# Contraction of two slots at a time, the norm's shift on ScalarE, one output buffer and a ring of nine in a selective-scan kernel

### What does this kernel compute?

```python
xr, gate = split(x @ W_in.T, 2); xr = xr + t_emb[:, None, :]
xc = silu(causal_depthwise_conv4(xr) + b_conv)
xn = (xc - xc.mean(-1)) / sqrt(xc.var(-1) + 1e-5) * ln_g + ln_b
Bm, Cm, dt = split(xn @ W_xproj.T, 3)
dt = tanh(dt @ W_dt.T + b_dt) * 0.01
Ad = 1.0 + dt * (-tanh(A_log))
Bd = Bm * minimum(norm(xn), 1.0)
def step(h, (ad, bd, xt, ct)):                 # 1024 steps in order
    h = clip(h * ad[:, :, None] + bd[:, :, None] * xt[:, None, :], -10, 10)
    return h, einsum('bd,bdh->bh', ct, h)
y = scan(step) + D * xn
out = x + (y * silu(gate)) @ W_out.T
```

### Which lines change?

The contraction of slots 2m-2 and 2m-1 is done together at t = 8m, where each slot had its own place at every fourth step. The ring has 9 tiles and is indexed by the global step; VectorE waits for the first slot of a pair ahead of the step that follows t = 8m. `select` is at t = 17 (it was at 16), `to_channels(1)` at t = 19 (18), and two parts of the gate projection are placed elsewhere. The one-column product `shift` is an activation of ScalarE in place of a VectorE operation. `decays` stands behind `rows_out`. The output tile is single and is stored in the same chunk in which it is made.

```diff
--- before
+++ after
@@ -21,7 +21,7 @@
 NG = T // GRP
 SLOTS = T // 4
 PAIRS = T // 2
-RING = 8
+RING = 9
 XB = 4
 SPLIT = 3
 JROWS = 8
@@ -39,7 +39,7 @@
 
 
 XR0_AT, XR1_AT, OUT_AT = (5, 6, 7, 8), (14, 15, 16, 17), (10, 11, 12, 14, 18, 19, 20, 22)
-GATE0_AT, GATE1_AT = (23, 24, 26, 27), (28, 30, 31, 31)
+GATE0_AT, GATE1_AT = (23, 25, 26, 27), (28, 29, 30, 31)
 
 V_BCONV, V_G, V_B, V_D, V_TEMB, V_ALL = TAPS, TAPS + 1, TAPS + 2, TAPS + 3, TAPS + 4, TAPS + 4 + B
 
@@ -157,7 +157,7 @@
         y_sum = sb("y_sum", [P, 32, GRP])
         yg = sb("yg", [P, NT * B, T])
         x_res = sb("x_res", [P, DM])
-        o_sb = [sb(f"o_sb{i}", [P, DM]) for i in range(2)]
+        o_sb = sb("o_sb", [P, DM])
 
         xb = [ps(f"xb{i}") for i in range(XB)]
         y_ps = ps("y_ps")
@@ -387,11 +387,11 @@
                     return v if isinstance(v, int) else sp.snap(v)
 
                 k1, k2, pairs = val(k - 1), val(k + 2), val(k * PAIRS + 1)
-                stored_before = val((k - 2) * DMA)
+                stored_before, k0 = val((k - 1) * DMA), val(k)
                 by_h = [val(k * 2 + (3 + h)) for h in range(2)]
                 by_third = [val(k * 3 + (5 + h)) for h in range(2)]
                 turned = val(job_a(k, A_XT) + 1) if front1 else None
-                at_back, at_prev, at_next = val((k - 2) * T), val((k - 1) * T), val((k + 4) * T)
+                at_prev, at_next = val((k - 1) * T), val((k + 4) * T)
                 if front2b:
                     if has(k, 0, NCH):
                         sp.wait_ge(x_bc, pairs)
@@ -407,21 +407,19 @@
                     if has(k, 2, NCH):
                         sp.wait_ge(out_ready, k1)
                     sp.dma_start(x_res[:, :], x[:, bass.ds(at_prev, T), :]).then_inc(res_loaded, DMA)
-                if has(k, 2, NCH):
-                    if has(k, 3, NCH):
-                        sp.wait_ge(stored, stored_before)
-                    sp.dma_start(out[:, bass.ds(at_back, T), :], o_sb[kp][:, :]).then_inc(stored, DMA)
                 if has(k, -3, NCH - 5):
                     sp.wait_ge(a_full, turned)
                     sp.dma_start(x_in[:, :], x[:, bass.ds(at_next, T), :]).then_inc(x_loaded, DMA)
+                if has(k, 1, NCH):
+                    if has(k, 2, NCH):
+                        sp.wait_ge(stored, stored_before)
+                    sp.wait_ge(out_ready, k0)
+                    sp.dma_start(out[:, bass.ds(at_prev, T), :], o_sb[:, :]).then_inc(stored, DMA)
                 if at(k, -3):
                     for dst, src in ((w_in_s[:, :, DI:2 * DI], w_in_rows[:, :, DI:2 * DI]), (w_out_s[:, :, :], w_out)):
                         sp.dma_start(dst, src).then_inc(late_loaded, DMA)
 
             chunks(sp, one)
-            sp.wait_ge(stored, DMA * (NCH - 1))
-            sp.wait_ge(out_ready, NCH)
-            sp.dma_start(out[:, S - T:S, :], o_sb[(NCH - 1) % 2][:, :]).then_inc(stored, DMA)
             sp.wait_ge(stored, DMA * NCH)
 
 
@@ -477,7 +475,7 @@
                 for c in range(4):
                     t = 4 * slot + c
                     s = 4 * r + c
-                    mm = pe.matmul(y_ps[32 * c:32 * c + 32, :], cw[grp][:, 32 * s:32 * s + 32], g[:, t % RING, :],
+                    mm = pe.matmul(y_ps[32 * c:32 * c + 32, :], cw[grp][:, 32 * s:32 * s + 32], g[:, (k * T + t) % RING, :],
                                    start=(r == 0), stop=(r == 3), tile_position=(0, 32 * c))
                 mm.then_inc(y_batch, 1)
 
@@ -661,8 +659,10 @@
                             pe.wait_ge(uw_loaded, (k + 2) * (UW_DMAS * DMA))
                             bring_pair(k + 1, np_, 0)
                     if t == 0 and back:
+                        contract(k - 1, SLOTS - 2)
                         contract(k - 1, SLOTS - 1)
-                    if t % 4 == 0 and t > 0 and scan:
+                    if t % 8 == 0 and t > 0 and scan:
+                        contract(k, t // 4 - 2)
                         contract(k, t // 4 - 1)
                     if t == 1 and front2a:
                         to_tokens(k, 0)
@@ -681,14 +681,14 @@
                         in_quad(b_bank, b_full, x_t[k3], 0, 0, s)
                     if t == 11 and front2b:
                         to_channels(k, np_, 0)
-                    if t == 16 and front2b:
+                    if t == 17 and front2b:
                         select(k, np_)
                     if t in XR1_AT and front1:
                         s = XR1_AT.index(t)
                         if s == 0:
                             open_b(k, B_XR1)
                         in_quad(b_bank, b_full, x_t[k3], 1, 0, s)
-                    if t == 18 and front2b:
+                    if t == 19 and front2b:
                         to_channels(k, np_, 1)
                     if t in OUT_AT and back:
                         out_part(k - 1, OUT_AT.index(t))
@@ -745,12 +745,12 @@
                     act.wait_ge(gated, k * 2)
                 act.activation(y_sum[:, :, :].rearrange("p a t -> p (a t)"), o_ps[:, :], ACT.Copy).then_inc(y_turned, 1)
 
-            def product_out(k, kp):
+            def product_out(k):
 
                 act.wait_ge(o_full, k * 3 + 3)
-                if has(k, 2, NCH):
-                    act.wait_ge(stored, (k - 1) * DMA)
-                act.activation(o_sb[kp][:, :], o_ps[:, :], ACT.Copy).then_inc(out_rows, 1)
+                if has(k, 1, NCH):
+                    act.wait_ge(stored, k * DMA)
+                act.activation(o_sb[:, :], o_ps[:, :], ACT.Copy).then_inc(out_rows, 1)
 
             def gates(k, quad, chunk_par):
 
@@ -844,6 +844,8 @@
 
             def normed(k, kp):
 
+                act.wait_ge(rstd_ready, k + 3)
+                act.activation(shift[:, :], raw[:, KIND:KIND + 1], ACT.Copy, scale=rstd[:, :]).then_inc(shift_ready, 1)
                 act.wait_ge(shift_ready, k + 3)
                 act.wait_ge(square_done, k * 2 + 6)
                 for h in range(2):
@@ -972,9 +974,10 @@
                     x_norm(k)
                 if front2b:
                     times_d(k, np_, 0)
-                    decays(k, np_)
                 if scan:
                     rows_out(k, 0)
+                if front2b:
+                    decays(k, np_)
                 if front1:
                     taps_of(k, 1)
                 if front2b:
@@ -982,7 +985,7 @@
                 if front2a:
                     middle(k)
                 if back:
-                    product_out(k - 1, np_)
+                    product_out(k - 1)
                 if front1:
                     silu(k + 3, 0, cv)
                 if front2b:
@@ -1041,12 +1044,9 @@
                 elif piece == 1:
                     dve.wait_ge(var_step, k + 3)
                     dve.tensor_scalar(var[:, 1:2], var[:, 0:1], square[:, 1:2], 0.0, ALU.subtract, ALU.min).then_inc(var_ready, 1)
-                elif piece == 2:
+                else:
                     dve.wait_ge(std_ready, k + 3)
                     dve.reciprocal(rstd[:, :], std[:, :]).then_inc(rstd_ready, 1)
-                else:
-                    dve.wait_ge(rstd_ready, k + 3)
-                    dve.tensor_tensor(shift[:, :], raw[:, KIND:KIND + 1], rstd[:, :], ALU.mult).then_inc(shift_ready, 1)
 
             def project(k, kp, piece):
 
@@ -1058,6 +1058,7 @@
                     if has(k, 0, NCH - 2):
                         dve.wait_ge(decay_ready, k + 1)
                     dve.wait_ge(bcd_step, k + 3)
+                    dve.wait_ge(rstd_ready, k + 3)
                     dve.scalar_tensor_tensor(out=bcd[kp][:, :], in0=bcd_part[:, :], scalar=rstd[:, :], in1=w_rows[:, 1, :],
                                              op0=ALU.mult, op1=ALU.add).then_inc(bcd_ready, 1)
 
@@ -1106,8 +1107,6 @@
                     project(k, kp, 0)
                 if place == (8, 0):
                     variance(k, 2)
-                if place == (8, 1):
-                    variance(k, 3)
                 if place == (9, 0):
                     project(k, kp, 1)
                 if place[0] in (18, 19, 20, 21, 22) and place[1] == 0:
@@ -1137,7 +1136,7 @@
                         if at(k, -2):
                             dve.wait_ge(w_rows_ready, 1)
                         project(k, kp, 0)
-                        for piece in range(4):
+                        for piece in range(3):
                             variance(k, piece)
                         project(k, kp, 1)
                         affine(dve, k, kp, 0)
@@ -1166,12 +1165,14 @@
                         dve.wait_ge(clipped, k * T + t)
                     if t % 2 == 0:
                         dve.wait_ge(x_bc, k * PAIRS + (t // 2 + 1))
-                    dve.scalar_tensor_tensor(out=w[:, :], in0=g[:, (t - 1) % RING, :], scalar=par[kp][:, 0, t:t + 1],
+                    if t % 8 == 1 and not (first and t == 1):
+                        dve.wait_ge(y_batch, k * SLOTS + t // 4 - 1)
```

(9 more changed lines are left out.)

### What did one profiled run look like?

The page is one execution under the profiler, slowest core; times in us unless marked ns, Lnnn a source line. Parts: engine busy times, 40 slices in busy tenths (PEclk is TensorE's granted clock), DMA queues, the critical chain, the costliest instruction groups (busy, mean ns, idle before and its releaser), DMA issues.

```text
span 1484.0 us, 30338 instructions
## 1 busy us (share of the span) xinstructions
PE 1409.6 (95%) x9696; PEld 861.2 (58%) x9696; DVE 1344.6 (91%) x2540; ACT 957.9 (65%) x2407; POOL 1000.9 (67%) x955
## 2 busy tenths in 40 slices
PE   6679999999999999999999999999999999998884
PEld 6555655566566655656655666665556666654331
DVE  5599999999999999999999999999999999999993
ACT  4776677766667677666767766677776666774100
POOL 2246777777778777777787777777777777775222
PEclk8899999999999999999999999999999999999997
DMA  6333233333323233333323333332333332323300
GB/s 209 66 60 62 57 63 63 81 69 71 80 62 65 63 75 72 68 80 65 66 63 71 75 70 76 71 64 64 66 80 67 73 78 61 64 56 72 73 15 21
DMA packets 155782, 103.07 MB, mean 69 GB/s; under 512 B 74736, under 2 KB 142576, under 8 KB 155520
## 3 DMA queue, kind: packets, MB, share of 16 engines
q1 hardware_dynamic: 155648, 101.34, 31.7%
HBM read 23.71 MB, written 8.39 MB: 22 GB/s over the span
## 4 chain that ended last, share of the span: by engine, by line
PE 85%; DVE 9%; ACT 2%; issue 2%; POOL 1%; DMA 0%; POOLq 0%; SPq 0%; DVEq 0%; ACTq 0%
PE b_bank L444 23%; PE y_ps L480 15%; PE o_ps L503 15%; PE xb L465 12%; PE a_bank L444 8%; DVE w L1169 5%; PE o_ps L517 4%; DVE g L1174 3%; PE a_bank L549 2%; PE o_ps L496 2%; PE b_bank L528 1%; PE a_bank L528 1%; PE a_bank L457 1%; ACT taps L776 1%; PE o_ps L579 0%
## 5 line engine op out<-in xcount | busy, mean ns | idle before, releaser
L1169 DVE SCALAR_TENSOR_TENSOR w<-g,par,xb 128x512 f32<-128x512 f32 x1024 | 764.7, 747 | 54.3 <-PE xb L465 16.4
L1174 DVE TENSOR_SCALAR g<-w 128x512 f32<-128x512 f32 x1024 | 478.0, 467 | 25.8
L444 PEld LDWEIGHTS b_bank<-x_t,w_in_s 128*128 128x128 f32 x2944 | 349.3, 192 | 88.1 <-issue 85.7
L444 PE MATMUL b_bank<-x_t,w_in_s 128*128 128x128 f32 x2944 | 386.2, 281 | 1.7 <-ACT taps L776 0.9
L480 PE MATMUL y_ps<-g,cw 128*32 128x512 f32 x2048 | 276.6, 612 | 3.6 <-DVE g L1174 3.4
L503 PE MATMUL o_ps<-w_out_s,yg 128*128 128x512 f32 x512 | 274.6, 631 | 3.4 <-POOL yg L1214 3.4
L776 ACT ACTIVATE taps<-b_bank,vec_s 128x128 f32<-128x128 f32 x960 | 254.9, 418 | 20.7 <-PE b_bank L444 20.6
L465 PE MATMUL xb<-xs,uw 64*128 64x512 bf16 x1024 | 225.1, 436 | 19.4 <-DVE w L1169 19.3
L465 PEld LDWEIGHTS xb<-xs,uw 64*128 64x128 bf16 x1024 | 73.3, 140 | 178.2 <-issue 80.8
L1205 POOL TENSOR_TENSOR y_sum<-y_sum,d_xn 128x512 f32<-128x512 f32 x64 | 94.3, 1473 | 115.1 <-DVE w L1169 94.0
L444 PEld LDWEIGHTS a_bank<-x_t,w_in_s 128*128 128x128 f32 x1024 | 126.5, 195 | 53.0 <-issue 50.3
(11 more groups left out here) (114 smaller groups left out, 1601.8 us busy)
## 6 DMA issues: line engine op xcount, KB each, us to landing
xs<-parts SPq DMA_DIRECT2D x512, 128.0 KB
x_in<-x_d SPq DMA_DIRECT2D x32, 256.0 KB
uw<-u_turned SPq DMA_DIRECT2D x512, 4.0 KB
x_res<-x_d SPq DMA_DIRECT2D x32, 256.0 KB
out_d<-o_sb SPq DMA_DIRECT2D x32, 256.0 KB
w_in_s<-w_in_d SPq DMA_DIRECT2D x4, 512.0 KB, 7.9
w_in_s<-w_in_d SPq DMA_DIRECT2D x1, 2048.0 KB, 15.6
w_out_s<-w_out_d SPq DMA_DIRECT2D x1, 2048.0 KB, 19.6
```

The source lines that it names most:

```text
L444: mm = pe.matmul(bank[:, TOK * s:TOK * s + TOK], w_in_s[:, c, col0 + chan(jh):col0 + chan(jh) + P], src[:, c, :], start=(c == 0), stop=(c ...
L1169: dve.scalar_tensor_tensor(out=w[:, :], in0=g[:, (t - 1) % RING, :], scalar=par[kp][:, 0, t:t + 1], in1=xb[t % XB][:, :], op0=ALU.mult, op ...
L1174: dve.tensor_scalar(g[:, t % RING, :], w[:, :], LIM, -LIM, ALU.min, ALU.max).then_inc(clipped, 1)
```

### How fast was the old version?

| what | value |
|---|---|
| median of 3 runs | 1485.08 us |
| the profiled execution's own time / its span | 1485.92 / 1484.0 us |
| busy in the span: TensorE, VectorE, ScalarE, GpSimd | 1409.6, 1344.6, 957.9, 1000.9 us |
| chain that ended last | PE 85%, DVE 9%, ACT 2% |
| busy in the stretch 400 to 800 us: PE, DVE, ACT, POOL | 400.00, 377.89, 280.52, 304.30 us |
| busy in the stretch 1380 to 1430 us: PE, DVE | 41.00, 46.87 us |
| granted TensorE clock in the stretch 400 to 800 us | 1.00 |

### What was expected?

TensorE was taken to bound the kernel; merges saving 0.8 us a chunk, less what is taken back, net about 0.5 us, 15 us over some 30 chunks, with 2 us allowed for stalls: 1470 us expected, range 1458 to 1481.

### Did it help?

Change in run time: +2.9%.

The kernel after takes 1528.1 us (1527.78 to 1530.17, 4 runs) against 1485.41 us before in the same comparison: ratio 1.029, 95% interval 1.0277 to 1.0303, so 43 us slower. 1470 us was forecast.

The account below looks back on a forecast made before the run.

Parts of the forecast that it names:

- VectorE's new wait for the merged contraction: At every eighth step, holding VectorE up to 1 us while TensorE has a backlog; claimed to cost only VectorE's idle time.
- 2 us allowed for stalls: Allowance of 2 us over the whole kernel for stalls, set against the net saving of 15 us.
- The strongest way to the other side: Doubled contraction delays scan pairs, VectorE runs dry: 0.7 us a chunk beyond merges' saving, 1492 us; slower by over 0.2%: 0.08.
- The saving of the merges: On TensorE, two contraction slots in a row pay the tiling change once: four merges save about 0.8 us a chunk.
- The 0.15 us behind the slot: Tiling change's cost, up to 0.15 us, on the product behind a contraction slot: 1.06 us against 0.91 in a row.
- the prediction's gross sum: Saving of four merges a chunk on TensorE, about 4 x 0.2 = 0.8 us, before anything taken back.
- What is taken back: On TensorE: selection away from a contraction, 0.1 to 0.2 us more; transpose between two output products, 0.05 us.
- The net of 15 us: TensorE saving after what is taken back: about 0.5 us a chunk over some 30 chunks with full TensorE work.
- its 36 us: Busy time VectorE loses with the shift, 1.14 us each, off the path; claimed as slack for the less even TensorE stream.
- the prediction's reserve for the uneven stream: Slack VectorE gains from losing the shift, 36 us of busy time, needed for the less even TensorE stream.
- the single output tile: The single output buffer, claimed to be stored well before its reuse.
- ScalarE took the shift: ScalarE claimed to have a third of its time free for the shift.

### Why was the prediction wrong?

**The main cause: VectorE's new wait for the merged contraction.** The prediction saw it and counted it as harmless: the wait "should cost VectorE only idle time it has", with 2 us allowed for stalls. Two kernels whose contraction reads a constant tile, so that the output lacks the scan's part, differ by this wait alone: with it the time was 1530.3 us, without it 1490.4. The kernel as changed takes 1528.1. So the wait costs about 40 us, nearly the whole 43 us of the result.

The step that failed is the reading of VectorE's idle time. It was busy for 378 of 400 us before, but the 22 us left were not a reserve. The groups of the multiply-add and of the clip in the stretch 400 to 800 us, first of the kernel before, then of the kernel after:

```profile
L1169 DVE SCALAR_TENSOR_TENSOR w<-g,par,xb 128x512 f32<-128x512 f32 x298 | 222.5, 747 | 14.7 <-PE xb L465 3.8
L1174 DVE TENSOR_SCALAR g<-w 128x512 f32<-128x512 f32 x298 | 139.8, 469 | 7.4
...
L1170 DVE SCALAR_TENSOR_TENSOR w<-g,par,xb 128x512 f32<-128x512 f32 x289 | 216.0, 748 | 31.0 <-PE y_ps L478 21.0
L1175 DVE TENSOR_SCALAR g<-w 128x512 f32<-128x512 f32 x289 | 138.9, 481 | 7.1
```

Only 3.8 of the 22.1 us of idle time were spent waiting for TensorE; the rest are gaps of a few hundredths of a microsecond between one operation of VectorE and the next, and they are still there after. By an estimate from these rows, VectorE waited 0.4 us a chunk before and 2.3 us after, and was busy for 0.5 us a chunk less (377.9 us for 298 steps before, 361.9 us for 289 after; a chunk has 32); that leaves 1.4 us more, and the chunk grew by 1.34 us, from 43.03 to 44.37. VectorE was thus nearly as tight as TensorE.

How the loss reaches TensorE: it may bring a pair for the scan only when the two steps that last used its banks are done, and VectorE can start them only when they are there, so each engine has a lead of about two steps and no more. After the waits of 1.17 us at t = 25 and 0.49 us at t = 1 VectorE has no lead left at t = 8; in the steps up to t = 14, where TensorE has lost a contraction from its stream and has little to do, TensorE catches up with VectorE and stands still for 0.99 us. Over the whole kernel TensorE's idle time ahead of these pairs rose from 19.4 to 59.8 us, and its busy time fell from 400.0 us of 400 to 389.6; without the wait the same doubled contractions leave it 399.7. The strongest way to the other side, "the doubled contraction delays the pairs for the scan", named the wrong link: VectorE's multiply-add waited 1.8 us in all for pairs and 74.7 us for the contraction.

The trace shows this chain; these are pieces of the chain of work that ended last in the kernel after, in order of time (start, us, what):

```profile
722.21 0.45 PE xb L463 x2
722.66 0.73 DVE w L1170
...
725.21 1.14 DVE g L1175
...
728.43 0.46 PE xb L463 x2
728.89 0.74 DVE w L1170
...
730.91 0.44 PE xb L463 x2
```

From t = 8 to t = 14 the chain runs over VectorE's steps, and in this chunk before and after that over TensorE alone. The clip of 1.14 us lies on it; but with GpSimd moved so that this clip took 0.41 us the kernel took 1527.1 us, as the time came back in a later clip and in a wait for ScalarE. On the page of that kernel the chain of work that ended last runs over TensorE for 33% of the span only, and for 22, 20 and 10% over VectorE, ScalarE and GpSimd. What limits the chunk once the clip is freed was not settled.

**The saving of the merges was taken at about three times its size.** The step was: 0.11 us saved at the slot and up to 0.15 us behind it, 0.8 us for four merges a chunk. Two slots in a row take 1.85 us against 2 x 0.99 us, which is 0.13 us saved a merge. The 0.15 us behind the slot were misread. In the kernel after an output product takes 0.86 us between two full-size matmuls (732.28 to 733.14), 0.96 us with a matmul of another shape on one side (740.55 to 741.51), and 1.06 us with one on both sides (741.88 to 742.94, between two pairs). The product read in the prediction stood between a contraction and a pair and took 1.06 us; with the contraction gone it stands between two pairs and still takes 1.06 us. Nor does all of the 0.13 us arrive. With the merges and without the wait a chunk took 43.13 us, with single slots 43.41 us, so that four merges give 0.28 us and not 0.52; the product ahead of the pair of t = 14, for one, took 1.14 us in place of 1.06, and why was not settled. On the clock the merges are worth 6.3 us (1490.4 against 1496.7 us), where the prediction's gross sum was 25 (0.8 us in 32 chunks). The Trainium skill, TensorEngine Tiling (Array Packing), section Key Properties, says that changing the tiling mode drains TensorE. The trace agrees with that: a slot takes 0.99 us ahead of a full-size matmul and 0.88 us ahead of another one with 32 columns. A merge takes away one such change and not two.

**What is taken back was too small.** `select` between two projections was put at 0.1 to 0.2 us a chunk and costs 0.33, and it now has a change of shape on either side. The transpose between two output products was put at 0.05 us, and that is what it costs (2.36 us against 2.31 for the same work, 739.15 to 741.51 after and 716.29 to 718.60 before). With single slots and no wait, all else as changed, the kernel took 1496.7 us; with `select` and the transpose of the second half put back as well, 1488.3. So the two places cost 8.4 us, more than the merges give: even without the wait the change is no gain. The remaining 3 us over the kernel before were not taken apart; no run put the shift alone back.

**Two sums do not add up as written.** The net of 15 us less 2 us for stalls gives 1472 us and not 1470. And 0.7 us a chunk beyond what the merges save, in 32 chunks, ends at about 1507 us and not at 1492. Neither reaches the measured 1528.1 us.

**The shift did leave VectorE, but its 36 us did not become slack.** It took 1.14 us for one element a partition while GpSimd was in a tensor operation; the shortest of the 32 took 0.15 us. Before, GpSimd then waited 1.02 us for ScalarE, which had waited for the shift, and VectorE's `bcd` and clip of step 9 started in that gap. On ScalarE the shift is done sooner, GpSimd has no gap there, and `bcd` and the clip take 1.69 us in place of 0.70. With the merge and without the wait VectorE was busy for 1342.1 us, against 1344.6 before: the prediction's reserve for the uneven stream was 2.5 us instead of 36. The Trainium skill, SBUF — State Buffer, section SBUF: two separate sides, says that a VectorE operation with two inputs in SBUF or in a two-port mode and a GpSimd operation share a port pair as an exclusive lock, that whichever starts first has it for the whole instruction and the other fully blocks. The trace agrees: with the wait moved between the multiply-add and the clip, the clip came behind GpSimd's operation and took 1.34 and 1.54 us in place of 0.43, all clips together 45 us more, and the kernel took 1533.8 us.

**What held.** TensorE's stream bounds the kernel before and without the wait (85% of the chain of work that ended last in both), if only by a little; the single output tile, stored in its own chunk, appears in no wait for `stored`; ScalarE took the shift in 0.29 us.

### What carries over to other kernels?

Where two engines run in lockstep over a short ring or few banks, idle time of the faster one is not a reserve. Look up how much of it the trace puts down to waiting for the other engine (here 3.8 of 22.1 us), as the rest is gaps between operations that no wait can use. Ask of every new wait how much lead it takes away and where, in the next few steps, the bounding engine has little work. Price a merge by the number of shape changes of TensorE that it removes, with the neighbours on both sides read from the timeline, and count those that moved pieces add. Work that leaves VectorE may only change which of its operations meets GpSimd; look at what starts in the place that is freed, and put no wait between two VectorE operations if GpSimd is paced by the first.

### What did the runs show of the hardware?

- A VectorE operation on one element a partition took 0.15 us at the shortest and 1.14 us in the mean, as in most chunks GpSimd was in a tensor operation. Clips of 0.43 us took up to 1.54 us when GpSimd's operation had started first. The multiply-add, which has one input in PSUM, kept its mean of 747 ns in every kernel.
- Four float32 matmuls of 32 columns at four column positions, 512 wide, occupy TensorE for 0.88 us in a row with others of their kind and 0.99 us ahead of a full-size one. An output product of the same width takes 0.86 us between two full-size matmuls, 0.96 us with a matmul of another shape (32 columns, or the bfloat16 pair on 64 rows) on one side, and 1.06 us with one on both sides.
